# Scores ahead of the transposes in every turn of the last graph

**Profiler page.** The page is one execution under the profiler, slowest core; times in us unless marked ns, Lnnn a source line. Parts: engine busy times, 40 slices in busy tenths (PEclk is TensorE's granted clock), DMA queues, the critical chain, the costliest instruction groups (busy, mean ns, idle before and its releaser), DMA issues.

```text
span 1178.3 us, 30093 instructions
## 1 busy us (share of the span) xinstructions
PE 1142.9 (97%) x10881; PEld 1010.3 (86%) x10881; DVE 907.2 (77%) x2370; ACT 775.6 (66%) x1764; POOL 388.6 (33%) x982
## 2 busy tenths in 40 slices
PE   8899999999999999999999999999999999999986
PEld 7778888988889888888988889888888988889865
DVE  4667786887968778786887968778687887968886
ACT  4256666676666776666676766776667676766775
POOL 4223142432424233242432424233242331423243
PEclk9999999999999999999999999999999999999999
DMA  7292568476476755668475485754667366565860
GB/s 218 35 172 47 131 86 154 77 101 131 73 150 93 108 115 84 129 95 153 68 107 129 68 159 89 111 120 76 132 99 153 64 100 133 75 99 90 124 103 19
DMA packets 84914, 125.81 MB, mean 107 GB/s; under 512 B 7320, under 2 KB 36128, under 8 KB 84768
## 3 DMA queue, kind: packets, MB, share of 16 engines
q1 hardware_dynamic: 84768, 123.90, 59.7%
HBM read 44.18 MB, written 8.39 MB: 45 GB/s over the span
## 4 chain that ended last, share of the span: by engine, by line
PE 87%; DVE 7%; ACT 2%; issue 2%; DMA 1%; POOL 1%; SPq 0%; POOLq 0%; DVEq 0%; ACTq 0%
PE job L560 37%; PE turn L703 16%; PE ctx_ps L728 10%; PE score L685 9%; PE job L636 6%; PE ctx_ps L560 4%; PE ctx_ps L738 2%; PE job L615 2%; DVE probs L917 2%; DVE hids_l L1026 2%; DVE hids_h L1024 1%; PE job L652 1%; ACT y L824 1%; DMA q_stack<-q_l 1%; ACT probs L812 1%
## 5 line engine op out<-in xcount | busy, mean ns | idle before, releaser
L812 ACT ACTIVATE probs<-probs,shift 128x512 f32<-128x512 f32 x512 | 366.4, 717 | 63.0 <-POOL shift L1148 62.7
L917 DVE CUSTOM_DVE_ANT_0 probs<-score,mask 128x512 f32<-128x512 f32 x512 | 331.9, 686 | 69.4 <-PE score L685 69.4
L1148 POOL TENSOR_SCALAR shift<-rowmax 128x1 f32<-128x1 f32 x512 | 108.5, 215 | 575.9 <-DVE rowmax L917 574.0
L797 ACT ACTIVATE probsT<-turn 128x512 f32<-128x512 f32 x384 | 225.9, 588 | 94.0 <-PE turn L703 93.8
L703 PE MATMUL turn<-ident,probs 128*128 128x128 f32 x2048 | 270.4, 273 | 14.0 <-ACT probsT L797 13.7
L703 PEld LDWEIGHTS turn<-ident,probs 128*128 128x128 f32 x2048 | 233.4, 140 | 40.3 <-ACT probs L812 19.7
L685 PE MATMUL score<-k_stack,q_stack 128*128 128x512 f32 x496 | 179.5, 437 | 1.3 <-DMA q_stack<-q_l 0.3
L728 PE MATMUL ctx_ps<-probsT,v_use 128*32 128x128 f32 x4096 | 125.9, 274 | 0.9 <-DVE y L989 0.9
L838 ACT ACTIVATE prod_h<-job 128x512 fp32r<-128x512 f32 x96 | 57.5, 599 | 100.2 <-PE job L636 56.0
L728 PEld LDWEIGHTS ctx_ps<-probsT,v_use 128*32 128x32 f32 x4096 | 107.7, 110 | 12.9 <-issue 12.5
L1050 DVE TENSOR_TENSOR prod_l<-job,prod_h 128x512 fp32r<-128x512 f32 x96 | 65.1, 689 | 56.2 <-ACT prod_h L838 54.9
(11 more groups left out here) (126 smaller groups left out, 2508.7 us busy)
## 6 DMA issues: line engine op xcount, KB each, us to landing
mask<-in_adj SPq DMA_DIRECT2D x64, 256.0 KB, 4.7
k_stack<-k_h SPq DMA_DIRECT2D x62, 256.0 KB, 5.6
k_stack<-k_l SPq DMA_DIRECT2D x62, 256.0 KB, 8.2
adj_in<-in_adj SPq DMA_DIRECT2D x15, 1024.0 KB, 12.2
q_stack<-q_h SPq DMA_DIRECT2D x60, 256.0 KB, 9.5
q_stack<-q_l SPq DMA_DIRECT2D x60, 256.0 KB, 10.5
x_in<-in_x SPq DMA_DIRECT2D x16, 512.0 KB, 9.5
out<-y SPq DMA_DIRECT2D x64, 128.0 KB, 2.1
```

The source lines that it names most:

```text
L797: act.activation(probsT[:, turned_place(g, k), :], turn_ps[k % 2][:], ACT.Copy).then_inc(copied_act, 1)
L812: act.activation(ring, ring, ACT.Exp, bias=shift[:, k % 8:k % 8 + 1], scale=SCORE_SCALE, accum_out=rowsum[:, step // 2 % 2, column:column ...
L917: dve.tensor_tensor_reduce(probs[:, soft(b, i), :], score_ps[i % 2][:], mask[:, t, :], 1.0, float(np.finfo(np.float32).min), ALU.mult, ALU ...
L1148: pool.tensor_scalar(shift[:, h:h + 1], rowmax[:, h:h + 1], -SCORE_SCALE, None, ALU.mult).then_inc(shift_ready, 1)
```

**Starting point.**

| | before |
|---|---|
| profiled execution, its own time | 1180.26 us |
| its span | 1178.3 us |
| granted TensorE clock, mean | 0.998 |
| PE busy | 1142.9 us (97%) |
| VectorE busy | 907.2 us (77%) |
| ScalarE busy | 775.6 us (66%) |
| GpSimd busy | 388.6 us (33%) |

**Reference program.**

```python
q, k, v = (proj(Wq, bq), proj(Wk, bk), proj(Wv, bv))
scores = jnp.einsum('bhqd,bhkd->bhqk', q, k) * SCALE
mask = (adj_matrix + bond_matrix)[:, None, :, :]      # both are adj here
scores = scores * mask
attn = jax.nn.softmax(scores, axis=-1)
ctx = jnp.einsum('bhqk,bhkd->bhqd', attn, v)
```

**Change tried.** While the attention of the last graph runs (`b == B - 1`), the two scores of a turn are issued after a single context part and before the two transposes, where they stood after the transposes and the joint context part. All other graphs keep their order, and no instruction is added or taken away on any engine.

```diff
                     context(single)
                     turn_reciprocals(single)
+
+                    if b == B - 1:
+                        scores(b, first)
+                        scores(b, second)
                     turn(b, first)
                     turn(b, second)
                     context(joint)
                     turn_reciprocals(joint)
-                    if (b, p) != STACK_LAST_AT:
+                    if (b, p) != STACK_LAST_AT and b != B - 1:
                         scores(b, first)
                         scores(b, second)
                     out_product(b, second)
```

**Outcome.** New time over old: 1.0037, so close to no change.

The kernel takes 1184.7 us after the change (median of 6 runs, 1184.36 to 1185.07) against 1180.23 us before (6 runs, 1180.07 to 1180.76). The ratio is 1.0037, 95% interval 1.0026 to 1.0047: it is 4.5 us slower. The profiled execution has a span of 1183.1 us where it was 1178.3 us, and the sums of busy time are nearly the same for VectorE (907.7 us) and ScalarE (776.0 us), while TensorE's rose from 1142.9 to 1146.0 us with the same number of instructions. So no work was added: the difference is waiting, and TensorE work that ran slowly.

What follows compares the result with a forecast made beforehand. The prediction took a chain of waits between TensorE and nearly full ScalarE, 4.76 us per round of two turns, as the bound. Losses of 1.2 us at the third turn and about 0.5 us after, 1.7 us in all, gave 1181.8 us, range 1179.8 to 1183.8.

Steps and rivals of the forecast that it cites:

- the likeliest case: Whole kernel: 1.7 us lost as transposes stand behind scores that wait for masks, giving 1181.8 us; within 0.2% had chance 0.58.
- The first term: Third turn of the last graph: second score waits for the late mask, reciprocals move from 1129.58 to 1130.8, 1.2 us lost.
- the second term: Next turns of the last graph, before the rounds are steady: about 0.5 us lost to the same wait for masks.
- The claim below it: Steady rounds beside the last graph: the chain loses 0.47 us and gets 0.47 us back, length kept within 0.1 us.
- The way to the other side: Last graph: VectorE masks ahead, ScalarE fills 0.24 us idle per round, 1.7 us faster, 1178.4 us; faster by over 0.2%: 0.05.

**Why the prediction was wrong.**

The main cause of the slowdown: there are two PSUM banks for scores, so a score waits until the score two slots before it is masked by VectorE. With the scores in front, TensorE, which works in order, keeps the transposes back for the length of that wait, though their own data are there, and the context and both copying engines follow them. Giving the scores four banks in the same new order, so that they wait for the mask four slots before, brought the kernel to 1179.53 us from 1184.7 us, against 1180.03 us for the kernel before in that comparison; the same four banks in the old order changed nothing (1180.09 us).

Point by point:

- I forecast 1181.8 us, with 1179.8 to 1183.8 as range; it became 1184.7 us, outside the range. I gave "within 0.2%" the best chance, 0.58, and the ratio is 1.0037. The direction of the likeliest case and its mechanism, transposes behind scores that wait for masks, were right. Two terms of the sum were too small, the first because it priced TensorE's work at the full clock, the second because it left out a cost that is paid once.
- The first term was the third turn of the last graph, where the masks are late: 1.2 us forecast. With that turn alone in the new order the kernel lost 2.95 us. I had charged the wait, and then took the transposes and the context at the durations that they have in the trace of before. But in the wait of 2.77 us TensorE was idle, its granted clock then was 0.50 from about 1127.6 to 1131.0 us, and the eight 128x128 pieces of the two transposes took 1.91 us in place of 1.04 and the context 2.41 us in place of 1.96. From the end of the second mask (1126.83 + 0.69 = 1127.52) to the reciprocals at 1132.84 us that made 5.3 us, where my sum had 3.7 (1127.14 to 1130.8). With 24 transposes of the identity run during the wait the clock stayed at 1.00, that distance was 3.7 us (1126.26 + 0.68 = 1126.94 to 1130.67), and the kernel got back 1.6 us: 1183.1 us. Among the ten runs with the third turn alone in the new order, the one whose mean granted clock was as high as in the kernel before (0.999) took 1181.59 us against 1180.28 us before; these 1.3 us are near the 1.2 us of the sum. So the wait was priced about right, and the low clock was the missing part. That the clock fell behind the idle stretch agrees with the Trainium skill, "TensorE: Matmul & The Clock Gate", Part 1, which says that the throttled state is the default and that activity releases it.
- The forecast of about 0.5 us for all other turns was the second term. With the new order from the seventh turn on alone, 1.5 us were lost; with all turns but the third, 1.9 us. The claim below it, that the steady rounds keep their length within 0.1 us, held nearly: 4.77 and 4.89 us in turn, against 4.76. What I left out is the passage from one rhythm to the other. In the old order the first transpose of a turn did not wait for VectorE's masks of the turn before: in the seventh turn it began at 1137.96 us, and those masks ran from 1138.36 to 1139.65 us. In the new order it waits for the second of those masks and begins at 1140.01 us. VectorE's copy and masks follow it, and two turns further the chain stands at 1145.52 us where it was 1144.18 us: 1.3 us lost once, and 0.1 us more in the rounds behind. That this passage is the cause of the 1.5 us is read from the two traces. I had compared the two rounds by the pieces that TensorE and ScalarE do in them, and a shift between two steady rhythms does not show there.
- The first turn was not in my sum. Its scores wait for a transfer (0.7 us of wait in the trace after), and the first mask began at 1121.47 us where it was 1121.13. This is a few tenths at most, and no run took it apart.
- The parts add up only roughly: 2.95 us for the third turn and 1.9 us for the rest make 4.8 us, 4.5 us were measured. In the two profiled executions the delay grows like this: 0.4 us at the first of the masks that the third turn waits for (1126.22 against 1125.84 us), 3.3 us at the reciprocals behind its context part (1132.84 against 1129.58), 4.7 us in the steady rounds (1153.60 against 1148.95), 4.8 us at the end of the span.
- The way to the other side, that early scores let VectorE mask ahead for a gain, did not happen with two banks. With four banks the kernel took 1179.53 against 1180.03 us, too small a gain to be told from nothing by its interval (ratio 0.9986 to 1.0005), and the rounds still take 4.76 us (from 1138.60 to 1143.36 us and on to 1148.12), so ScalarE's idle time in them was not filled there either.

**What to carry to other kernels.**

Before an instruction is moved forward on an engine that works in order, ask what it waits for and not what it costs: whatever stands behind it inherits that wait, and with two buffers the wait reaches back only one turn. Where a new order opens an idle stretch on TensorE, price the work behind it at the low clock as well, and look whether work that is free could fill the stretch. A steady round of the same length does not mean the same time, as going over into it can cost once; add a buffer first if the move makes the buffer the limit.

**What the runs showed of the hardware.**

An idle stretch of 2.77 us on TensorE in one kernel, and of 3.32 us in another, was followed by more than 3 us at a granted clock of 0.50 (1.2 GHz). In the first the fall came 0.6 us behind the end of the idle stretch, at about 1127.6 us, when the second score began: the records show 1.00 from 1126 to 1127 us, 0.80 in the next microsecond and 0.50 from 1128 to 1131 us. In the second it came at about 1126.5 us, just before the scores began at 1126.64 us, so the whole of both scores ran at the low clock. It did not come to the same extent in every run of that second kernel: its ten runs have mean granted clocks from 0.995 to 0.999, and their times go from 1183.98 down to 1181.59 us with it. At the low clock eight 128x128 transposes took 1.91 us against 1.04, and 24 transposes of the identity, 2.78 us of work without any use, kept it at 1.00 and made the kernel 1.6 us faster. An idle stretch of 1.02 us, in the run with the new order from the seventh turn on, was followed by no slow work: the eight transposes behind it took 1.03 us.
